# A decoder layer on one core: a new order of expert tiles and shared blocks, one split step for two turned blocks, full-height down products, a new tail

### What is the reference?

```python
x = x + attn(layernorm(x), ...)            # RWKV-like mixing, 32 heads of 8, bias, group norm, gate
x = x + xattn(layernorm(x), ctx_512, ...)  # 16 heads of 16, causal softmax over 128 keys
x = x + ffn(layernorm(x), ...)             # below;  x is (16, 128, 256)

def ffn(h, router_w, w_gate, w_up, w_down, sw_gate, sw_up, sw_down, shared_gate_w):
    # E = 8 experts, TOP_K = 2, H = 256, I = 176 per expert, SI = 704 shared
    shared = (silu(x @ sw_gate) * (x @ sw_up)) @ sw_down
    probs = softmax(x @ router_w.T)
    top_w, top_i = top_k(probs, 2)                 # weights divided by their sum
    h = silu(x @ w_gate[e]) * (x @ w_up[e])        # of the chosen experts
    routed = sum of top_w * (h @ w_down[e])
    return routed + sigmoid(x @ shared_gate_w)[:, None] * shared
```

### Which lines change?

- Order: woven groups take six shared blocks, three tiles, then for each of the four batches of cross attention one shared block and three tiles, and two shared blocks at the end. Points get other numbers of ticks (n3 1 for 2, n5 2 for 1, y0 1 for 2). The last group takes nine shared blocks, 15 tiles, three shared blocks.
- Split: where a tick turns an x tile and an h block, both land side by side in one bank, and one ScalarE copy and one VectorE subtraction make the halves of both. The buffers become twelve units of 256 columns.
- Down products: the unused rows of the down weights are zeroed once, and the products take all 128 rows, with the hidden block turned in 128 columns.
- Tail: VectorE makes the low halves of the shared blocks; the earlier group's residual adds come after the routing and the first ticks; ranks come after two ticks; the second half of the shared sum has a bank of its own (2); the gathers are issued four each in the last two ticks; `pos` has two copies.

```diff
-    TAIL_AHEAD = SFB
+    TAIL_AHEAD = 9
...
+        units, unitsF = sb_with_view("units", "unitsF", [P, 12, HT])
+        xTf = units[:, 0:8, :].rearrange("p (h z k) t -> p h z k t", h=2, z=2)
+        hT = units[:, 8:12, :].rearrange("p (s z) t -> p s z t", s=2)
...
+        WOVEN = shared(*range(SFB)) + routed(0, 1, 2)
+        for b in range(GB):
+            WOVEN += shared(SFB + b) + routed(*range(3 * b + 3, 3 * b + 6))
+        WOVEN += shared(SFB + GB, SFB + GB + 1)
+        LAST = shared(*range(TAIL_AHEAD)) + routed(*range(RT)) + shared(*range(TAIL_AHEAD, FN))
...
-        COUNT = dict(n0=1, n1=2, n2=2, n3=2, n4=1, n5=1, y0=2, r0=1, r1=1, r2=1)
+        COUNT = dict(n0=1, n1=2, n2=2, n3=1, n4=1, n5=2, y0=1, r0=1, r1=1, r2=1)
...
# GpSimd
-                if n >= TICKS - 4:
-                    gather(f, 2 * (n - TICKS + 4))
-                    gather(f, 2 * (n - TICKS + 4) + 1)
+                if n >= TICKS - 2:
+                    for q in range(4):
+                        gather(f, 4 * (n - TICKS + 2) + q)
...
# ScalarE
+            def turned_high(f, n):
+                act.wait_ge(turned, turns_by(f, n))
...
+                act.activation(split_units(f, n, 0), split_source(f, n), ACT.Copy).then_inc(t_hi, 1)
...
# TensorE
+                for w, (kind, r) in enumerate(TURNS[f][n]):
+                    o = PS[turn_bank(f, n)][:, w * HT:(w + 1) * HT]
...
-                mm(o, h2[0:I2, 0, P:2 * P], wDf[0:I2, bass.ds(e * C + DM * C, C)], start=False, stop=False, skip_group_check=True)
-                mm(o, h2[0:I1, 1, P:2 * P], wDf[0:I1, bass.ds(e * C + DM * C, C)], start=False, stop=True,
+                mm(o, h2[:, 0, P:2 * P], wDf[:, bass.ds(e * C + DM * C, C)], start=False, stop=False, skip_group_check=True)
+                mm(o, h2[:, 1, P:2 * P], wDf[:, bass.ds(e * C + DM * C, C)], start=False, stop=True,
                    skip_group_check=True).then_inc(down_done, 1)
...
+                elif not late(g):
+                    rank_tokens(g)
             for n in range(TICKS):
+                if n == 2:
+                    rank_tokens(NG - 1)
                 ffn_tick(NG - 1, n)
...
# VectorE
+            def turned_low(f, n):
+                dve.wait_ge(t_hi, turns_by(f, n))
+                tt(split_units(f, n, 1), split_source(f, n), split_units(f, n, 0).bitcast(F32), ALU.subtract).then_inc(t_lo, 1)
...
+            def low_part(f, m):
+                c, slot, hr = f * NI + item(f, "s", m), hidden_slot(f, "s", m), hidden(m)
+                dve.wait_ge(h_hi, f * FN + m + 1)
+                tt(hT[hr, slot, 1, :], hb[hr, c % 2, :], hT[hr, slot, 0, :].bitcast(F32), ALU.subtract).then_inc(s_lo_end, 1)
...
+                    nc.vector.tensor_copy(wDf[I2:P, DM * C:(DM + E) * C], none[I2:P].to_broadcast([P - I2, E * C])).then_inc(down_zero, 1)
...
-                if g:
-                    routed_out(g - 1, 0)
-                    routed_out(g - 1, 1)
-
...
+                if late(g):
+                    ffn_tick(g, 0)
+                    ffn_tick(g, 1)
+                    copy_rank(g)
+                    place_tokens(g)
+                    for n in range(2, 5):
+                        ffn_tick(g, n)
...
+                if late(g):
+                    routed_out(g - 1, 0)
+                    ffn_tick(g, 5)
+                    routed_out(g - 1, 1)
+                elif g:
                     copy_rank(g)
+                    routed_out(g - 1, 0)
+                    routed_out(g - 1, 1)
```

More of the change, by code:

```diff
@@ L131, in decoder_layer @@
         xm = A[:, R2 + 1032:R2 + 3080].rearrange("p (s n) -> p s n", s=4)
-        yg = [A[:, R2 + 3080 + q * C:R2 + 3080 + (q + 1) * C] for q in range(3)] + [rk[:]] + [ring[:, q, :] for q in range(4)]
+        yg = [A[:, R2 + 3080 + q * C:R2 + 3080 + (q + 1) * C] for q in range(4)] + [ring[:, q, :] for q in range(4)]
         att = A[:, R2:R2 + 4096].rearrange("p (s n) -> p s n", s=8)
@@ L335, in decoder_layer @@
         xs_in = [sem(f"xs_in{s}") for s in range(2)]
[L336 to L339, removed]
+        turned = sem("turned")
+        t_hi = sem("t_hi")
+        t_lo = sem("t_lo")
         y_out = sem("y_out")
@@ L449, in down_lag, with shared, routed @@
-        def down_lag(f):
-            return 1 if f + 1 < NG else 2
+        def shared(*ms):
+            return [("s", m) for m in ms]
+        def routed(*rs):
+            return [("r", r) for r in rs]
+        WOVEN = shared(*range(SFB)) + routed(0, 1, 2)
[3 more added lines that the diff above has]
+        LAST = shared(*range(TAIL_AHEAD)) + routed(*range(RT)) + shared(*range(TAIL_AHEAD, FN))
@@ new lines, in decoder_layer, with item, item_at, late @@
+        ITEMS = [WOVEN] * (NG - 1) + [LAST]
+        assert all(len(items) == NI for items in ITEMS)
+        def item(f, kind, i):
+            return ITEMS[f].index((kind, i))
+        def item_at(f, n, kind):
+            return ITEMS[f][n][1] if 0 <= n < NI and ITEMS[f][n][0] == kind else None
+        def late(f):
+            return f + 1 == NG
+        def turns_in(f):
+            first = item(f, "r", 0)
+            at = {}
+            if late(f):
+                at[first - 1] = [("x", 0), ("x", 1)]
+                for r in range(RT + 1):
+                    at[item(f, "r", r) if r < RT else item(f, "r", RT - 1) + 1] = [("x", r + 2)] * (r + 2 < RT) + [("h", r - 1)] * (r > 0)
+            else:
+                at[first - 1] = [("x", 0)]
+                for r in range(RT + 1):
+                    at[item(f, "r", r) if r < RT else item(f, "r", RT - 1) + 1] = [("x", r + 1)] * (r + 1 < RT) + [("h", r - 1)] * (r > 0)
+            return at
@@ new lines, in decoder_layer, with turns_by, turn_of, turn_bank @@
+        TURNS = [turns_in(f) for f in range(NG)]
+        TURN_BASE = [sum(len(t) for t in TURNS[:f]) for f in range(NG)]
+        def turns_by(f, n):
+            return TURN_BASE[f] + sum(at <= n for at in TURNS[f])
+        def turn_of(f, kind, r):
+            return next(turns_by(f, n) for n in TURNS[f] if (kind, r) in TURNS[f][n])
+        def turn_bank(f, n):
+            return 3 + turns_by(f, n) % 2 if late(f) else 4
+        def hidden_slot(f, kind, i):
+            if kind == "s":
+                return i % 2 if i < SFB or late(f) else 0 if i == FN - 1 else 1
+            return i % 2 if late(f) else 0
@@ new lines, in split_units, with split_source, down_tick @@
+        def split_units(f, n, z):
+            at = [z * 2 + r % 2 if kind == "x" else 8 + 2 * hidden_slot(f, "r", r) + z for kind, r in TURNS[f][n]]
+            return units[:, at[0]:at[-1] + 1:max(1, at[-1] - at[0]), :]
+        def split_source(f, n):
+            w = len(TURNS[f][n])
+            return PS[turn_bank(f, n)][:, 0:w * HT].rearrange("p (w t) -> p w t", w=w)
+        def down_tick(f, kind, i):
+            at = item(f, kind, i)
+            if kind == "s" or late(f):
+                return at + 2
+            return item(f, "r", i + 1) if i + 1 < RT else at + 1
@@ new lines, in downs_at, with downs_to, slot_freed @@
+        def downs_at(f, n):
+            return [("r", r) for r in range(RT) if down_tick(f, "r", r) == n] + [("s", m) for m in range(FN) if down_tick(f, "s", m) == n]
+        DOWNS = [sum((downs_at(f, n) for n in range(TICKS)), []) for f in range(NG)]
+        assert all(len(d) == NI for d in DOWNS)
+        def downs_to(f, kind, i):
+            return f * NI + DOWNS[f].index((kind, i)) + 1
+        def slot_freed(f, kind, i):
+            slot = hidden_slot(f, kind, i)
+            for k, j in reversed(DOWNS[f][:DOWNS[f].index((kind, i))]):
+                if hidden_slot(f, k, j) == slot:
+                    return downs_to(f, k, j)
+            for k, j in reversed(DOWNS[f - 1]) if f else ():
+                if hidden_slot(f - 1, k, j) == slot:
+                    return downs_to(f - 1, k, j)
+            return 0
@@ L453, in loads_before, with y_ahead, shared_bank, low_made @@
+        def y_bank(f, r):
+            return 0 if late(f) else 5 + (f * NI + down_tick(f, "r", r) + 1) % 2
+        def y_ahead(f, n):
+            done = [r for kind, r in downs_at(f, n - 1) if kind == "r"]
+            return done[0] if done and not late(f) else None
+        def shared_bank(f, half):
+            return 2 if late(f) and half else 7
+        def low_made(f, m):
+            return (s_lo_end, m + 1) if late(f) else (s_lo, f * FN + m + 1)
         def loads_before(f, r):
@@ L552, in ffn_tick @@
                     load_tile(f, 1)
[L553 to L558, removed]
+                for kind, r in TURNS[f].get(n, ()):
+                    if kind == "x" and r + 2 < RT:
+                        load_tile(f, r + 2)
+                for kind, r in downs_at(f, n):
+                    if kind == "r":
+                        sp.wait_ge(y_out, f * RT + r + 1)
+                        sp.dma_start(ysD[r * P:(r + 1) * P, :], ring[:, 2 + r % 2, :]).then_inc(ys_in[r % 2], 16)
             def store_out(f):
@@ L943, in ffn_tick @@
```

(108 more changed lines are left out.)

231 lines of the change are left out of this document (92 added, 139 removed).

### Where does the old version spend its time?

How to read it: one execution, slowest core, us unless ns; L and a number is a source line. 1 busy time by engine, 2 the same in 40 slices (tenths; PEclk the granted TensorE clock), 3 DMA queues, 4 the chain that set the end, 5 groups by cost and what they waited for, 6 DMA issues and landing times.

```text
span 749.3 us, 14812 instructions
## 1 busy us (share of the span) xinstructions
PE 608.1 (81%) x5639; PEld 450.4 (60%) x5639; DVE 469.2 (63%) x1061; ACT 302.9 (40%) x698; POOL 248.6 (33%) x314
## 2 busy tenths in 40 slices
PE   7898778787877788889878779869987788449992
PEld 6444554357666567446756558526866568348891
DVE  6987878787545557868745546778744554633532
ACT  5844431243255544313344545323344555223540
POOL 7762336184111105445210014526201112541014
PEclk9999999798999989979999999999998999968996
DMA  8942000010211100311021100122011110221312
GB/s 208 314 146 64 2 2 1 1 58 15 57 50 56 37 30 22 87 41 44 22 71 51 49 30 15 51 68 68 15 36 50 50 37 15 71 80 44 113 47 84
DMA packets 44470, 43.15 MB, mean 58 GB/s; under 512 B 9769, under 2 KB 41842, under 8 KB 44402
## 3 DMA queue, kind: packets, MB, share of 16 engines
q1 hardware_dynamic: 39426, 31.98, 14.6%
q0 software_dynamic: 3072, 8.39, 3.5%
q10 hardware_dynamic: 1904, 1.84, 0.7%
HBM read 26.07 MB, written 16.12 MB: 56 GB/s over the span
## 4 chain that ended last, share of the span: by engine, by line
PE 50%; DVE 26%; POOL 7%; ACT 7%; issue 6%; DMA 1%; POOLq 0%; DVEq 0%
DVE nm L1957 5%; DVE A L1875 4%; PE bank L1187 3%; PE bank L1395 3%; PE bank L1191 3%; PE bank L1302 2%; PE bank L1406 2%; PE bank L1270 2%; PE bank L1192 2%; PE bank L1193 2%; PE bank L1272 2%; PE bank L1271 2%; PE bank L1479 2%; PE bank L1525 2%; POOL xs_rows L724 2%
## 5 line engine op out<-in xcount | busy, mean ns | idle before, releaser
L808 POOL TENSOR_SCALAR_AFFINE_SELECT A<-A 128x512 f32<-128x512 f32 x56 | 34.0, 640 | 255.3 <-ACT A L1068 255.2
L1875 DVE TENSOR_TENSOR A<-bank,decay 128x512 f32<-128x512 f32 x128 | 77.9, 679 | 7.5 <-PE bank L1395 7.3
L712 POOL TENSOR_TENSOR hT<-hb,hT 128x256 fp32r<-128x256 f32 (+1 forms) x48 | 35.1, 732 | 100.8 <-ACT hT L911 100.7
L1298 PE MATMUL bank<-wD,hT 128*128 x60 | 23.1, 385 | 43.7 <-DVE hT L1796 43.7
L1790 DVE TENSOR_TENSOR xTf<-bank,xTf 128x256 fp32r<-128x256 f32 x60 | 25.3, 421 | 50.9 <-ACT xTf L922 50.9
L1191 PE MATMUL bank<-xTf,wH 128*128 128x256 f32 x176 | 56.2, 319 | 0.6 <-ACT A L941 0.6
L1819 DVE TENSOR_TENSOR hb<-hb,bank 128x256 f32<-128x256 f32 (+1 forms) x48 | 20.1, 419 | 55.3 <-ACT hb L918 55.1
L1187 PE MATMUL bank<-A,wA 128*128 128x512 f32 x96 | 48.4, 647 | 7.5 <-DVE A L1730 6.9
L1395 PE MATMUL bank<-rbdV,A 32*128 32x512 f32 x256 | 47.0, 701 | 9.0 <-DVE A L1875 4.3
L1192 PE MATMUL bank<-xTf,wH 128*128 128x256 f32 x176 | 52.7, 299 | 0.0
L1193 PE MATMUL bank<-xTf,wL 128*128 128x256 f32 x176 | 52.6, 299 | 0.0
(11 more groups left out here) (262 smaller groups left out, 1676.6 us busy)
## 6 DMA issues: line engine op xcount, KB each, us to landing
A<-xs_rows SPq DMA_DIRECT2D x60, 128.0 KB, 2.1
ys_rows<-A SPq DMA_DIRECT2D x60, 128.0 KB, 1.7
A<-in_x SPq DMA_DIRECT2D x4, 512.0 KB, 4.1
res<-in_x SPq DMA_DIRECT2D x4, 512.0 KB, 4.7
out_x<-res SPq DMA_DIRECT2D x8, 256.0 KB, 2.2
xs_rows<-hb SPq DMA_DIRECT2D x1, 1920.0 KB, 14.1
rawW<-in_L_ffn_w_gate SPq DMA_DIRECT2D x2, 704.0 KB, 6.4
rawW<-in_L_ffn_w_up SPq DMA_DIRECT2D x2, 704.0 KB, 6.9
```

The costliest lines, as they stand in the source:

```text
L1298: mm(o, h2[:, 0, 0:P], wDf[:, bass.ds(e * C + DH * C, C)], start=True, stop=False, skip_group_check=True)
L1875: tt(att[:, (u % 2) * 4 + i, :].rearrange("p (j t) -> p j t", j=4), PS[SCORE_BANKS[(4 * u + i) % 7]][:, :].rearrange("p (j t) -> p j t", j=4),
```

### How long did it take before?

| | before |
|---|---|
| median of 3 runs | 758.68 us |
| profiled execution | 751.06 us, span 749.3 us |
| TensorE (PE) busy | 608.1 us, 81% |
| VectorE (DVE) busy | 469.2 us, 63% |
| ScalarE (ACT) busy | 302.9 us, 40% |
| GpSimd (POOL) busy | 248.6 us, 33% |
| granted TensorE clock, mean | 0.917 of full speed |

### What was expected?

TensorE was taken as the busiest engine where the change acts, yet often idle waiting for VectorE, GpSimd or the chosen experts. Terms: 758.7 - 20 (woven) - 18 (tail) = about 720 us, range 702 to 739 us.

### Faster or slower?

The edit saved 5.0% of the run time.

The changed kernel takes 718.1 us (median of 4 runs, 713.77 to 721.34) against 755.6 us for the kernel before in the same comparison: a ratio of 0.950, with a 95% interval from 0.9425 to 0.9575.

What follows compares the result with a forecast made beforehand.

Steps and rivals of the forecast that it cites:

- The sum: Whole kernel: 20 us less in the woven stages and 18 us less in the tail, 758.7 to about 720 us.
- Full-height products: Down products over 96 and 48 rows cost 0.29 us per tile; full rows save 6 us woven, 4 us in tail.
- half of it hides behind other waits: In the 45 woven tiles, half of the 0.29 us per tile is hidden, leaving 6 us to save.
- Shared blocks in the batches: Cross attention: a shared block after each query scores needs nothing from VectorE; 1.5 us back per batch, 18 us.
- the count of twelve equal batches: Woven stages: the same 1.5 us is counted back at each of 12 batches, 18 us.
- Tiles ahead of the query projection: Woven stages: three early tiles, with shared low halves queued behind GpSimd's masks, cost 4 us of the gain.
- The tail: queues: Tail: adds leave the routing's way, low halves leave GpSimd, nine shared blocks fill the wait; tiles about 11 us earlier.
- That term of 3 us: End of the tail: last gathers, formerly behind low halves on GpSimd, start some 3 us sooner after the last tile.
- The slower side: Woven: ScalarE held ahead of exponentials and query projection held, 2 us per batch, tail gain eaten: 766 us; slower chance 0.03.

### Why the time came out close to the forecast, and where its steps missed

**The cause.** The kernel got 37.5 us faster (755.6 to 718.1 us), by two parts of about the same size. Down products over all 128 rows, put alone into the kernel before, took it from 754.4 to 739.5 us; put back to 96 and 48 rows in the changed kernel they cost 20.1 us (738.2 us). The tail's new order of work on VectorE and GpSimd gave most of the rest: with the residual adds ahead of the routing, the shared blocks' low halves on GpSimd and six shared blocks ahead of the tiles again, the changed kernel took 740.1 us, 22 us more. These prices, each read in a different surrounding, are not exactly additive. The new order of tiles in the woven groups gave next to nothing in sum.

**The sum.** The forecast of 720 us, 20 us from the woven groups and 18 us from the tail, met the time, but not by its own terms, and so in part by luck. The spans show 10.9 us from the woven groups and 23.1 us from the tail: one sum was too large by 9 us and the other too small by 5 us, and inside the woven groups the terms were far off in both directions.

**Full-height products: mechanism right, size half.** The forecast read a gap of 0.29 us per tile from the 96-row product to the next transpose, and let half of it hide in the woven groups: 6 us there, 4 us in the tail. The array loses a little more than that reading: with the old rows in the changed kernel also the product after the next one comes 0.11 us late, and one tile follows the other after 2.39 us against 2.00 us. And it did not hide: with the old rows the woven groups took 523.7 us against 508.5 us, 0.34 us for each of 45 tiles. In the kernel before, full rows alone shortened the woven groups from 519.4 to 505.7 us, 13.7 us, and the tail by 5.2 us (read from single executions; the medians differ by 14.9 us in all). The step that failed is "half of it hides behind other waits". The wait for VectorE's low half ends at the first down product of a tile, so the gap at the fourth and fifth comes after it and shifts all that follows. The Trainium skill's page "TensorEngine Tiling (Array Packing)", section "Tiling Modes", says: "Changing tiling mode (not just tile) drains the TensorE". No trace names the mode of a product, but the trace fits this in that the loss stands at the step from 96 to 48 rows and at the step back (0.09 and 0.19 us more than between equal products); between 128 and 96 rows none showed (0.12 us).

**Shared blocks in the batches: 2 us each, but given back.** The forecast took 1.5 us of waiting off each of twelve batches of cross attention, 18 us, because a shared block's products need nothing from VectorE. With the old order put back the changed kernel took 727.2 us, 9.1 us more. The nine batch periods that have a batch behind them grew by 2.2 us, 19.5 us in all; the last batch of each group, where the new order has three tiles that used to be earlier, gained 3.3 us back, 10 us in all. So the step that failed is the count of twelve equal batches: tiles do not vanish from a batch, they go somewhere. Nor is the gain less waiting: TensorE's waits in a batch sum to 3.8 to 4.4 us with the new order and to 4.2 to 4.5 us with the old one. What differs is the clock: with the old order TensorE has two stretches at the lower level in each batch and a granted clock of 0.84 over it, with the new order one or none, 0.91 or 1.00. Its busy time in a batch is 16.2 to 16.9 us with two stretches, about 15.3 us with one, 13.9 us with none, so the clock would explain the whole difference in busy time. This is an estimate: by the periods, 18.2 us at a clock of 1.00 and 19.05 us at 0.91, it comes to only about half of the 2.2 us, and no run changes the clock alone.

**Tiles ahead of the query projection: 12 us, not 4.** The forecast allowed 4 us for three tiles ahead of the projection together with low halves that queue with GpSimd's masks. From the residual of self attention to the first maxima the three groups took 65.8 us, 53.8 us before, 12 us more. With the old order in the list but the new numbers of ticks at each point it was still 64.5 us, so this is not the mix of blocks; it goes with the third tick there, or with the merged split step, which no run isolates. Taken together, the new order, its points and the merged split gave the woven groups nothing that the traces show: 508.5 us, against 505.7 us for the kernel before with full rows alone, a difference smaller than the spread of either kernel's executions.

**The tail: queues, as forecast, and a little more.** The forecast said that residual adds ahead of the routing and low halves behind eight scatters hold the tail up. Putting the adds back alone cost 8.7 us (726.8 us): the first scatter came 26.4 us after the last cross attention residual, 18.6 us in the changed kernel. With the low halves on GpSimd and six shared blocks ahead put back as well, the time from that residual to the end grew from 88.2 to 108.7 us, with TensorE waiting 7.9 us for the chosen experts and 11.1 us for GpSimd. The forecast's parts were 11 us for an earlier start of the tiles, 4 us for shorter tiles and 3 us for earlier gathers, 18 us. Measured from the last cross attention residual the tiles start 10.1 us earlier (4.7 us to the first scatter and 5.4 us from it to the first tile); full rows give 5.2 us; the rest, about 8 us, is mostly the end, where the gathers no longer stand behind low halves. That term of 3 us was sized too small: before, the first of the last gathers was issued at 732.13 us, about 8 us after the last tile's products ended at 723.9 us, and now 2.4 us after the last tile's result was taken (699.72 against 697.36 us). The Trainium skill's page "GPSIMD Engine Reference", section "8. Key points", says that for elementwise work VectorE is about twice as fast as GpSimd. Here a low half took 0.73 us on GpSimd and 0.42 us on VectorE, but what it cost was its place in the queue behind eight scatters: up to 12.4 us of waiting on TensorE with the low halves put back on GpSimd.

**The slower side**, 766 us if ScalarE's work for shared blocks held the exponentials and early tiles held the query projection, did not come: the batches became shorter, by 2.2 us on average. The query projection was held, by 4 us per group, and the batches paid for it. The number itself does not come out of its terms: 24 us on 758.7 us, less the tail's 18 us, give about 765 us.

### What carries over to other kernels?

Look in the timeline at the start-to-start distances around products of another height or width, not at their durations: a distance of 0.53 us where equal products take 0.24 us is paid in every tile, and rows of zeros remove it. Before work is moved out of a place where TensorE waits, name the place where it goes and price it there too; a mean over the batches hides what the last batch takes over. A time met by the sum is no proof of its terms: compare each term with its own stretch, and the granted clock with it. At the end of a kernel read each in-order queue from the wait backwards: cheap steps (here 0.73 us low halves and 0.45 us adds) hold up all behind them for as long as they wait themselves.

### What did the hardware show that was not expected?

- A product behind a return from 48 to 128 rows is late as well as the return itself: 0.27 us between the first two full products of the next tile in place of 0.16 us, so the whole loss is 0.39 us and not 0.29 us.
- Waits of about 2 us in cross attention were often followed by TensorE's lower clock level for over 3 us (0.50 granted). With the old order put back this came twice in each of six batches, after waits of 2.1 us and of 1.9 us. With the new order the same wait of 1.89 us was followed by it in some batches and not in others: a batch from 587.50 us was granted 0.91 and took 19.08 us, the one ahead of it 1.00 and 18.20 us. So the length of that one wait does not decide it.
- Before the change the tail paid for its queues twice: from the first scatter to the first tile (661.2 to 680.3 us) the granted clock was 0.79, with waits of 9.0 us ahead of it and 7.6 us in it. After the change the corresponding stretch (646.6 to 660.3 us) and all tiles ran at 1.00.
